# Moving the second half of the gated product from VectorE to GpSimd, with a halved copy on ScalarE

## The diff under test

In all batches but the last one's feed-forward (the tail), ScalarE copies half the up from PSUM into h ahead of its tanh, VectorE does only the first product and with it frees the bank, and GpSimd multiplies h in place by that product. ScalarE's copy waits for GpSimd's product of two rounds earlier, and h_max waits for GpSimd's third product. GpSimd does its products at the rounds' own places in the program's order. The diff also has a like path for ctx_T, which is switched off, and splits a wait of TensorE in two where operands come from different engines.

```diff
+UP_BY_POOL = True
+CTX_BY_POOL = False
...
# ScalarE
                 elif name == "gate_up":
                     t, j = event[1:]
                     w, n = gate_w[j], len(gate_w)
-                    if n * t + j >= 2:
-                        act.wait_ge(silu_step, count(old, n * QT, n * t + j))
+                    if up_by_pool(kind):
+                        if old or n * t + j >= 2:
+                            act.wait_ge(up_done, count(old, n * QT, n * t + j - 1))
+                        act.activation(quarter(kind, t).h[:, j * GW:j * GW + w], work[:, w:2 * w], ACT.Copy, scale=0.5)
+                    elif n * t + j >= 2:
+                        act.wait_ge(silu_step, silus(old, n * t + j))
+                    elif UP_BY_POOL:
+                        act.wait_ge(up_done, count(old, n * QT, n * t + j - 1))
                     act.activation(tanh_g[:, (n * t + j) % 2, 0:w], work[:, 0:w], ACT.Tanh, scale=0.5).then_inc(tanh_ready, 1)
...
# VectorE
-                    dve.scalar_tensor_tensor(out=tanh_g[:, half, 0:w], in0=tanh_g[:, half, 0:w], scalar=1.0, in1=work[:, 0:w],
-                                             op0=ALU.add, op1=ALU.mult).then_inc(silu_step, 1)
-                    dve.wait_ge(silu_step, count(old, n * QT, n * t + j + 1))
+                    silu = dve.scalar_tensor_tensor(out=tanh_g[:, half, 0:w], in0=tanh_g[:, half, 0:w], scalar=1.0, in1=work[:, 0:w],
+                                                    op0=ALU.add, op1=ALU.mult)
+                    if up_by_pool(kind):
+                        silu.then_inc(this_drained, 1)
+                        return
+                    silu.then_inc(silu_step, 1)
+                    dve.wait_ge(silu_step, silus(old, n * t + j + 1))
                     dve.scalar_tensor_tensor(out=q.h[:, j * GW:j * GW + w], in0=tanh_g[:, half, 0:w], scalar=0.5,
                                              in1=work[:, w:2 * w], op0=ALU.mult, op1=ALU.mult).then_inc(this_drained, 1)
...
                     if name == "h_max":
-                        dve.wait_ge(*drained(kind, batch, ("gate_up", t, len(gate_w) - 1)))
+                        if up_by_pool(kind):
+                            dve.wait_ge(up_done, count(old, len(gate_w) * QT, len(gate_w) * (t + 1)))
+                        else:
+                            dve.wait_ge(*drained(kind, batch, ("gate_up", t, len(gate_w) - 1)))
...
# GpSimd
+                elif name == "gate_up" and up_by_pool(kind):
+                    t, j = event[1:]
+                    w, n = gate_w[j], len(gate_w)
+                    up = quarter(kind, t).h[:, j * GW:j * GW + w]
+                    pool.wait_ge(*drained(kind, batch, event))
+                    pool.tensor_tensor(up, up, tanh_g[:, (n * t + j) % 2, 0:w], ALU.mult).then_inc(up_done, 1)
```

More of the change, by code:

```diff
@@ L531, in by_pool, with up_by_pool, silus @@
     def by_pool(kind, event):
+        if event[0] == "ctx_T":
+            return CTX_BY_POOL and kind != "start" and event[2] == 0
         return kind != "tail" and event[0] in ("out_proj", "down", "xq_T")
+    def up_by_pool(kind):
+        return UP_BY_POOL and kind != "tail"
+    def silus(old, n):
+        return n if UP_BY_POOL else count(old, len(gate_w) * QT, n)
     DRAINS = {k: [sum(by_vector(k, e) == v for e in ROUND[k]) for v in (False, True)] for k in ROUND}
@@ L703, in build @@
         ctx_hi = sem("ctx_hi")
+        ctx_low = sem("ctx_low")
+        up_done = sem("up_done")
         xq_low = sem("xq_low")
@@ L787, in ready @@
                 return drained(kind, batch, event)
+            if event[0] == "ctx_T":
+                return ctx_low, count(batch, CHUNKS, event[1] + 1)
             return {"xq_T": xq_low, "out_proj": x1_ready, "down": x1_done}[event[0]], count(batch - 1, QT, event[1] + 1)
@@ L1032, in open_round @@
             def open_round(kind, batch, event):
-                for e in sorted(operands(event), key=lambda e: ROUND[kind][e])[-1:]:
+                needed = sorted(operands(event), key=lambda e: ROUND[kind][e])
+                for e in [e for e in needed if by_pool(kind, e)][-1:] + [e for e in needed if not by_pool(kind, e)][-1:]:
                     pe.wait_ge(*ready(kind, batch, e))
@@ L1247, in handle @@
                     a, w = chunk(c)
-                    act.copy(ctx_T[:, 2 * part, a:a + w], work[:, 0:w]).then_inc(ctx_hi, 1)
+                    if by_pool(kind, event):
+                        act.copy(ctx_T[:, 1, a:a + w].bitcast(F32), work[:, 0:w])
+                        act.copy(ctx_T[:, 0, a:a + w], work[:, 0:w]).then_inc(this_drained, 1)
+                    else:
+                        act.copy(ctx_T[:, 2 * part, a:a + w], work[:, 0:w]).then_inc(ctx_hi, 1)
                 elif name in ("q_proj", "k_proj"):
@@ L1426, in handle @@
                     a, w = chunk(c)
-                    dve.wait_ge(ctx_hi, count(nxt, 8, 2 * c + part + 1))
+                    if CTX_BY_POOL and kind != "start":
+                        dve.wait_ge(ctx_hi, count(batch, CHUNKS, 2 * CHUNKS + c + 1))
+                    else:
+                        dve.wait_ge(ctx_hi, count(nxt, 2 * CHUNKS, 2 * c + part + 1))
                     if part == 0:
@@ L1663, in handle @@
                     pool.tensor_tensor(xq_T[:, 1], heads_T[:], xq_T[:, 0].bitcast(F32), ALU.subtract).then_inc(xq_low, 1)
+                elif name == "ctx_T" and by_pool(kind, event):
+                    a, w = chunk(event[1])
+                    low = ctx_T[:, 1, a:a + w]
+                    pool.wait_ge(*drained(kind, batch, event))
+                    pool.tensor_tensor(low, low.bitcast(F32), ctx_T[:, 0, a:a + w].bitcast(F32), ALU.subtract).then_inc(ctx_low, 1)
+                elif name == "gate_up" and up_by_pool(kind):
+                    t, j = event[1:]
+                    w, n = gate_w[j], len(gate_w)
+                    up = quarter(kind, t).h[:, j * GW:j * GW + w]
+                    pool.wait_ge(*drained(kind, batch, event))
+                    pool.tensor_tensor(up, up, tanh_g[:, (n * t + j) % 2, 0:w], ALU.mult).then_inc(up_done, 1)
                 elif name == "add_bias":
```

## The program it belongs to

```python
gate = fp4_linear(x, w_gate)      # 256 -> 704
y = fp4_linear(x, w_up)           # 256 -> 704
h = jax.nn.silu(gate) * y
return fp4_linear(h, w_down)      # h is scaled and rounded to FP4 in blocks of 16 first
```

## Where the time went without the edit

| what | before |
|---|---|
| median of 3 runs | 3206.66 us (3206.11 to 3208.18) |
| profiled execution | 3209.18 us, span 3207.3 us |
| TensorE busy | 3128.4 us (98%) |
| VectorE busy | 2676.9 us (83%) |
| ScalarE busy | 2268.6 us (71%) |
| GpSimd busy | 1106.5 us (34%) |
| VectorE maxima of score pieces (L1555) | 2057.0 us, 4096 of 566 ns |

### Profiler output for the unedited kernel

How to read it: one execution, slowest core, us unless ns; L and a number is a source line. 1 busy time by engine, 2 the same in 40 slices (tenths; PEclk the granted TensorE clock), 3 DMA queues, 4 the chain that set the end, 5 groups by cost and what they waited for, 6 DMA issues and landing times.

```text
span 3207.3 us, 56187 instructions
## 1 busy us (share of the span) xinstructions
PE 3128.4 (98%) x19785; PEld 1652.6 (52%) x19785; DVE 2676.9 (83%) x6006; ACT 2268.6 (71%) x4692; POOL 1106.5 (34%) x1430
## 2 busy tenths in 40 slices
PE   8999999999999999999999999999999999999998
PEld 5444545545455554545545455454555545455446
DVE  7878889888888988889888887988889888897865
ACT  2667777677776777777776776777777777776763
POOL 1213333333333333334343333333323343333334
PEclk8999999999999999999999999999999999999999
DMA  4233233232222332133231232332233231232300
GB/s 103 55 56 55 38 58 59 37 68 40 54 52 44 67 48 53 37 63 59 37 68 34 54 59 39 66 53 47 44 62 57 40 68 32 53 59 38 48 20 11
DMA packets 121297, 163.33 MB, mean 51 GB/s; under 512 B 47381, under 2 KB 93862, under 8 KB 121018
## 3 DMA queue, kind: packets, MB, share of 16 engines
q1 hardware_dynamic: 120486, 158.91, 28.1%
q0 software_dynamic: 512, 0.81, 0.1%
q10 hardware_dynamic: 20, 0.01, 0.0%
HBM read 46.22 MB, written 8.39 MB: 17 GB/s over the span
## 4 chain that ended last, share of the span: by engine, by line
PE 80%; DVE 10%; ACT 8%; issue 1%; POOL 1%; DMA 0%; SPq 0%; POOLq 0%; ACTq 0%; DVEq 0%
PE out_ps L1179 21%; PE ring L1198 16%; PE ring L1166 14%; PE ring L1129 8%; DVE piece_max L1555 7%; ACT probs L1326 6%; PE ring L1140 6%; PE ring L1096 4%; PE ring L1104 3%; PE ring L1120 2%; PE ring L1085 2%; PE ring L1137 1%; PE ring L1114 1%; PE ring L1080 1%; ACT group_out L1330 1%
## 5 line engine op out<-in xcount | busy, mean ns | idle before, releaser
L1555 DVE TENSOR_REDUCE piece_max<-ring 128x1 f32<-128x402 f32 x4096 | 2057.0, 566 | 266.4 <-PE ring L1198 256.1
L1326 ACT ACTIVATE probs<-ring 128x512 f32<-128x512 f32 (+1 forms) x3328 | 1761.4, 606 | 501.5 <-PE ring L1166 492.0
L1179 PE MATMUL out_ps<-probs,v_ones 128*17 128x512 f32 x6656 | 884.6, 604 | 0.9 <-ACT probs L1326 0.9
L1198 PE MATMUL ring<-k_stack,q_stack 48*128 48x402 f32 x4096 | 828.5, 394 | 14.1 <-DVE piece_max L1555 4.5
L1166 PE MATMUL ring<-q_stack,k_stack 50*128 50x512 f32 (+1 forms) x3328 | 795.1, 446 | 6.9 <-DVE wgu_T L1441 1.2
L1198 PEld LDWEIGHTS ring<-k_stack,q_stack 48*128 48x128 f32 x4096 | 437.9, 186 | 439.2 <-DVE piece_max L1555 178.9
L1166 PEld LDWEIGHTS ring<-q_stack,k_stack 50*128 50x128 f32 (+1 forms) x3328 | 358.6, 182 | 562.4 <-issue 215.6
L1614 POOL TENSOR_SCALAR h<-h 128x704 f32<-128x704 f32 x60 | 46.7, 778 | 623.4 <-DVE h_small L1366 623.4
L1129 PE MATMUL ring<-wgu_T,xq_T 128*128 128x512 f32 (+1 forms) x1080 | 258.2, 383 | 1.9 <-POOL xq_T L1663 0.6
L1179 PEld LDWEIGHTS out_ps<-probs,v_ones 128*17 128x17 f32 x6656 | 110.5, 95 | 216.9 <-issue 165.5
L1129 PEld LDWEIGHTS ring<-wgu_T,xq_T 128*128 128x128 f32 x1080 | 191.6, 188 | 52.4 <-issue 21.6
(11 more groups left out here) (178 smaller groups left out, 2693.2 us busy)
## 6 DMA issues: line engine op xcount, KB each, us to landing
k_stack<-k_parts SPq DMA_DIRECT2D x252, 200.1 KB, 4.5
k_stack<-k_parts SPq DMA_DIRECT2D x252, 100.1 KB, 4.3
ctx_in<-in_ctx SPq DMA_DIRECT2D x46, 384.0 KB, 3.6
q_stack<-q_parts SPq DMA_DIRECT2D x254, 64.0 KB, 2.3
x_in<-in_x SPq DMA_DIRECT2D x16, 512.0 KB, 5.6
q_stack<-q_parts SPq DMA_DIRECT2D x254, 32.0 KB, 2.0
resid<-in_x SPq DMA_DIRECT2D x62, 128.0 KB, 2.7
out<-x SPq DMA_DIRECT2D x62, 128.0 KB, 1.8
```

The costliest lines, as they stand in the source:

```text
L1179: last = pe.matmul(out_ps[32 * j:32 * j + V1, :], v_ones[0:r, batch % 2, m, PER_GROUP * g + j, :], probs[0:r, prob_slot(batch, step, j // ...
L1198: pe.matmul(ring[:, bank(kind, batch, item), 0:PW], q_stack[rows, at, t * P:(t + 1) * P], k_stack[rows, at, a:b], start=True, stop=True).t ...
L1326: act.activation(probs[0:r, prob_slot(batch, step, j), :], ring[0:r, at, :], ACT.Exp, scale=SCORE_SCALE).then_inc(probs_ready, 1)
L1555: dve.tensor_reduce(piece_max[:, g % 2, 2 * u + half, t, c:c + 1], ring[:, at, 0:PW], AX_X, ALU.max).then_inc(pieces_max, 1)
```

## Forecast, written ahead of the run

TensorE was taken to bound most of the span (80% of the chain of waits). First quarter +1.2 us, second and third +0.3 each, fourth -0.4: +1.4 us a batch, about +20 over 15, less a little; 3223 us, range 3198 to 3241.

## Measured

Slower: a run takes 1.6% more time than it did.

| what | before | after |
|---|---|---|
| median of 4 runs | 3207.42 us (3206.11 to 3212.57) | 3260.64 us (3254.47 to 3261.03) |
| ratio | | 1.0155, 95% interval 1.0143 to 1.0167 |
| span of the profiled execution | 3207.3 us | 3259.0 us |
| TensorE busy | 3128.4 us (98%) | 3162.3 us (97%) |
| VectorE busy | 2676.9 us (83%) | 2601.0 us (80%) |

The change made the kernel 1.55% slower by the ratio of the runs; the medians lie 53 us apart. The load moved as meant: VectorE has 76 us less to do, GpSimd 120 us more. The chain of waits of after breaks off early (its shares sum to 6%), so nothing answers to the earlier trace rows, and the rest is read from tiles, waits and the timeline.

A forecast was written before the change was run, and what follows sets the result against it.

The forecast's parts named there:

- TensorE is the limit while the gate rounds run: Gate and up rounds: VectorE idles between products, so taking some 72 us off it buys little.
- 68 us of ScalarE copies cost little: ScalarE, all changed rounds: 180 added copies, 68 us by its tanh of the same shape; no separate cost in the sum.
- the statistics slip by 0.8 us and h_max by 2.2 us: First quarter: GpSimd's product precedes the residual add, two follow the layer norm; statistics slip 0.8 us, VectorE loses 2.2 us.
- 1.2 us of that reach TensorE: First quarter: of the 2.2 us VectorE loses at h_max, about 1.2 us were expected to delay TensorE.
- the ring: Banks freed by the score pieces behind h_max; expected to absorb a little of the about +20 us.
- The second and third quarters lose 0.3 us each, the fourth gains 0.4: Later quarters: second and third each wait for one product and one more copy; the fourth has h_max later.
- The sum is +1.4 us a batch: All four quarters of a batch together: +1.4 us, about +20 us over 15 batches, a little absorbed by the ring.
- The strongest way to the other side: Whole kernel: the ring hides the stalls, VectorE's 72 us return about 15 us, 3192 us; faster by over 0.2%: chance 0.22.

## Review

### Why the prediction was right in direction and too small

The main cause of the 53 us: in the first quarter of each batch's feed-forward, GpSimd does its first product ahead of the next quarter's residual add and its other two behind that quarter's layer norm, and VectorE's block maxima of h (h_max) now wait 2.2 us for the last of them. With the first quarter alone changed the kernel took 3253.05 us, 42 us over the kernel before; with the other three changed and the first left as it was, 5 us over it. With the layer norm moved behind the products in GpSimd's queue the changed kernel took 3229.04 us, 11 us over the kernel before with the same move.

- *TensorE is the limit while the gate rounds run, so less work on VectorE buys little.* Borne out as far as the runs go. VectorE lost 76 us of work, and no quarter but the fourth became faster, by 0.3 us; no run took that work off VectorE and did nothing else.
- *68 us of ScalarE copies cost little.* Right. The 180 copies took 66.5 us; added alone to the kernel before they cost 0.17%.
- *In the first quarter the statistics slip by 0.8 us and h_max by 2.2 us.* Right, read from the order of GpSimd's program and its durations before. The statistics waited 1.55 us where they had waited 0.66; h_max waited 2.22 us and started 2.02 us later into the quarter.
- *1.2 us of that reach TensorE.* This step failed in its size. TensorE's matmuls were 1.85 us later at the end of the quarter, nearly all of the 2.02 us. Eight maxima of score pieces stand behind h_max, and VectorE did them without a gap in both traces, so it caught nothing up, and TensorE found no free bank in the ring: its weight load waited 1.04 us for the first of these maxima.
- *The second and third quarters lose 0.3 us each, the fourth gains 0.4.* Only their sum was close, partly by luck, as the misses cancel: 0.05 and 0.56 us lost and 0.30 gained make 0.31 us, where 0.2 us was expected.
- *The sum is +1.4 us a batch, about +20 us over 15 batches, a little less for what the ring absorbs.* This is the other failed step: the stalls came to 2.16 us a batch, 32 us, and a fall of the TensorE clock behind them was put at nothing, without a reason. In one batch TensorE was busy for 2.94 of the 3.70 us around the hole, and then the granted clock stood at 0.5 for 3.4 us; such falls, of 3.4 to 13.7 us, came behind the first quarter in nine of 15 batches. With a tenth fall elsewhere that made some 20 us more.
- *The strongest way to the other side: the ring hides the stalls, and the work taken off VectorE comes back, 15 us.* No run shows it: with only the three quarters of short or no waits at h_max changed, the kernel was still 0.17% slower.

The GPSIMD Engine Reference of the Trainium skill (section 4.1, Engine selection) puts GpSimd about 2 times slower than VectorE for elementwise operations of two inputs. The trace agrees roughly, with 728 to 420 ns, a ratio of 1.7 between products that are not quite alike, as VectorE's also took in the factor 0.5 and read up from PSUM. That ratio isn't what decided: with the same slow products ahead of the layer norm in GpSimd's queue, h_max waited 0.71 us and not 2.22, and the kernel stood 0.35% over the kernel before with the same move.

That the falls of the clock come with this hole is shown by the runs: in the two kernels with the hole (the full change, and the first quarter alone) they came 10 to 12.2 us behind the start of the first quarter in 18 of 30 batches, with the layer norm moved in one of 15, and in the four other traces in none of 60. What stays open is why the clock held there in the other batches. In the first 12 us of the first quarter TensorE's matmuls stood idle for 0.86 to 0.90 us in the six batches of the full change where it held, for 0.84 to 0.95 us in the nine where it fell, and for at most 0.11 us before.

### What to carry to other kernels

Before a step goes to an idle engine, walk through that engine's program around it: here what the step stood behind there counted more than how long it took or how busy the engine was (34% before). Then look at who waits for the result in program order, and what stands behind that wait. Here waits of 0.8 us for the same product, in the second and third quarters of each batch, cost 0.2%, and one of 2.2 us ahead of eight reductions in a row cost 1.3% with the falls of the clock that came with it. Add to a forecast hole in TensorE's work what the granted clock may take behind it.

### What the runs showed of the hardware

Holes of 0.7 to 0.8 us between matmuls were followed by 3.4 to 13.7 us at a granted clock of 0.5 in nine batches of the changed kernel and not in the other six, in one and the same execution; a batch with a fall of 3.4 us took 1.1 to 1.5 us longer than one with none, and the eight transposes in it 1.97 us for 1.09. The clock also fell where no such hole stood right ahead: four falls of 3.4 us (one in the changed kernel, two with the copies alone, one in the kernel before with the layer norm moved) came 161 to 163 us into a batch, and the matmuls' records show TensorE busy for all of the 3.5 us ahead of each, as they do there in every batch of the kernel before, where it held. Their cause stays open. The Trainium skill, in Advanced Engine Details and Errata (section Clock Domains), says that the array's clock is gated to 1.2 GHz when idle; by the granted clock of 0.5 the trace agrees on the level, though TensorE had stood still for under one microsecond of the 3.70 ahead of the fall.
